# A residual addition, the spreading of the first condition weights and the split of the first expert weights, moved to other places in a transformer block

## The edit

In `attention`, when another group follows, the sixth step's `x2_tile(g, 5)` goes ahead of the last two of four `queries_rope` calls. In `absorb_weights`, VectorE copies the condition weights of the first four batches of group 0 and ScalarE those of the last four, after its own last copies. The high and low parts of the first two slices of the first expert's W1 are made at the end of `routing` instead of at the start of `experts`; the tiles `w1h` and `w1l` are given the addresses that `experts` uses for them, and in `experts` the two semaphores are only raised by two.

```diff
--- before.py
+++ after.py
@@ -100,14 +100,14 @@
     return last
 
 
-def spread_weights(nc, K, dve, g, batches):
+def spread_weights(nc, K, dve, g, batches, copy=None):
 
     for j in batches:
         h, n = j % 2, j // 2
         rows = slice(h * C, (h + 1) * C)
         s = dve.value_load(K["subj"][0:1, bass.ds(g * GB + j, 1)], min_val=0, max_val=NSUB - 1)
-        nc.vector.tensor_copy(K["wblk"][rows, n, rows], K["wsub"][rows, bass.ds(s, 1), :].squeeze(1)
-                              ).then_inc(K.sems["wblk_ready"], 1)
+        (copy or nc.vector.tensor_copy)(K["wblk"][rows, n, rows], K["wsub"][rows, bass.ds(s, 1), :].squeeze(1)
+                                        ).then_inc(K.sems["wblk_ready"], 1)
 
 
 def absorb_weights(nc, K, A, W):
@@ -223,6 +223,8 @@
             nc.scalar.copy(W["WBh"][:, :, :, :],
                            wb[:, :, :].unsqueeze(2).to_broadcast([P, 2, 2, DR])).then_inc(s_hi, 1)
             nc.scalar.copy(K["fside"][:, :], fside[:, :]).then_inc(s_hi, 1)
+            act.wait_ge(zeroed, 3)
+            spread_weights(nc, K, act, 0, range(GB // 2, GB), nc.scalar.copy)
 
         @block.gpsimd
         def _(pool):
@@ -270,7 +272,7 @@
                     nc.vector.tensor_scalar(K["sel"][:, :], K["subj"][:, :], K.parts["row"][0:2 * LOW, :], None,
                                             ALU.is_equal).then_inc(zeroed, 1)
                     dve.wait_ge(zeroed, 3)
-                    spread_weights(nc, K, dve, 0, range(GB))
+                    spread_weights(nc, K, dve, 0, range(GB // 2))
             dve.wait_ge(sum_mm, 1)
             nc.vector.tensor_copy(K["colsum"][:, :], bank_t["k"][:, 0:4].rearrange("p (i two) -> p i two", two=2)[:, :, 0])
 
@@ -803,9 +805,12 @@
                 mix_lo(g, 6)
                 if more:
                     keys_rope(g + 1)
-                    for u in range(UB):
+                    for u in range(2):
                         queries_rope(g + 1, u)
                 x2_tile(g, 5)
+                if more:
+                    for u in range(2, UB):
+                        queries_rope(g + 1, u)
                 x2_tile(g, 6)
                 if more:
                     less_max(g + 1, 0)
@@ -1239,6 +1244,10 @@
                                         value[:, mine, :].unsqueeze(3).to_broadcast([P, NT, NV, NCH]),
                                         ALU.mult).then_inc(S["row_ready"], 1)
 
+            for k in range(2):
+                pool.wait_ge(S["wt_hi"], TC + k + 1)
+                nc.gpsimd.tensor_tensor(K["w1l"][:, k, :, :], pair0_tiles(K)[0][:, :, k, :],
+                                        K["w1h"][:, k, :, :].bitcast(F32), ALU.subtract).then_inc(S["wt_lo"], 1)
             for k in range(4):
                 pool.wait_ge(fl_out[k], 16 * (NT // 4))
             pool.wait_ge(S["list_ev"], 1)
@@ -1293,6 +1302,9 @@
             logits(NG - 1)
             for n in range(EARLY * NPAIR + 1, NT):
                 back_tile(n)
+            act.wait_ge(K.sems["pair0_in"], 32)
+            for k in range(2):
+                nc.scalar.copy(K["w1h"][:, k, :, :], pair0_tiles(K)[0][:, :, k, :]).then_inc(S["wt_hi"], 1)
             for i in range(TC):
                 copy(K["xh"][:, 0, i, :], bank_t[i][:, :], "xt_mm", NG * TC + i + 1, "xt_hi")
 
@@ -1660,6 +1672,8 @@
         rows = K["rows"]
         xh, xl = K["xh"], K["xl"]
 
+        sb("w1_parts", [P, 2, 2, TC, P])
+        w1h, w1l = K["w1h"], K["w1l"]
         w1_raw, w2_raw = sb("w1_raw", [P, PAIRS - 1, TC, PAIR, P]), sb("w2_raw", [P, PAIRS - 1, PAIR, T])
         w1_pair0, w2_pair0 = pair0_tiles(K)
 
@@ -1669,7 +1683,6 @@
         def w2_at(pair, chunk):
             return w2_pair0[:, chunk, :] if isinstance(pair, int) and pair == 0 else w2_raw[:, pair - 1, chunk, :]
 
-        w1h, w1l = sb("w1h", [P, 2, TC, P], F32R), sb("w1l", [P, 2, TC, P], F32R)
         w2h, w2l = sb("w2h", [P, HELD, T], F32R), sb("w2l", [P, HELD, T], F32R)
         hid = sb("hid", [P, HELD, BT])
         hh, hl = sb("hh", [P, HELD, BT], F32R), sb("hl", [P, HELD, BT], F32R)
@@ -1794,8 +1807,7 @@
                 pool.sem_inc(waited[0], 2)
                 pool.sem_inc(waited[1], 1)
                 pool.dma_start(no_rows[:, :], A["bg"].rearrange("(o e) -> o e", o=1)).then_inc(S["scattered"], 16)
-                w1_low(0, 0, 0, 0, 0)
-                w1_low(1, 1, 0, 0, 1)
+                pool.sem_inc(S["w1_lo"], 2)
                 w2_low(0, 0, 0, 0, 0)
                 one(0, 0, (0, 1, 0), (0, 0, 1))
                 one(1, 1, (0, 1, 1), (0, 1, 0))
@@ -1862,8 +1874,7 @@
                                          scale=R["gate"][:, bass.ds(b * CH + c, 1)]).then_inc(S["y_ev"], 1)
 
             def first():
-                w1_high(0, 0, 0, 0, 0)
-                w1_high(1, 1, 0, 0, 1)
+                act.sem_inc(S["w1_hi"], 2)
                 w2_high(0, 0, 0, 0, 0)
                 one(0, 0, (0, 1, 0), (0, 0, 1))
                 one(1, 1, (0, 1, 1), (0, 1, 0))
@@ -2113,6 +2124,8 @@
             K[name + "_at"] = nc.sbuf_base
             K[name] = ctx.enter_context(nc.sbuf_tensor(name, [P, 2, TC, BT], F32R))
         K["pair0"] = K["stage"]
+        for k, name in enumerate(("w1h", "w1l")):
+            K[name] = nc.alloc_sbuf_tensor_at(name, [P, 2, TC, P], F32R, offset=nc.sbuf_base + k * 2 * TC * P * 4)
         routing(nc, K, A, out, flat, R)
         experts(nc, K, A, out, flat, R)
```

## What the kernel has to compute

```python
def reference(x, itok_B_0_7, fside_8xS_0, itok_B_0_6, ...):
    cond = einsum('bct,bcd->bdt', x, weights[itok_B_0_7]) + fside[itok_B_0_7][:, :, None]
    # attention on cond: 16 heads, 128 latent and 64 rotary features, causal
    h = cond @ WA + bA;  kv_lat, q_lat = split(h)
    kRt, qRt = rope(h @ WB + bB), rope(h @ WC + bC)
    attn = softmax(mask(scores(q_lat @ WUQ, kv_lat @ WUK, qRt, kRt)))
    x = x + (attn @ (kv_lat @ WUV)) @ WZ + bZ
    # linear layer with adapters, then the experts
    flat = x @ W.T + scaling * (x @ A[i].T) @ Bm[i].T
    logits = flat @ Wg + bg;  probs = softmax(top2(logits))
    for e in range(4):                      # the 1024 best tokens of each expert
        h = gelu(flat[sel] @ W1[e], exact)
        out[sel] += (h @ W2[e]) * p
    return x + out
```

## Baseline

| what | value |
|---|---|
| median of 3 runs | 1873.96 us (1873.61 to 1876.39) |
| profiled execution, its own time | 1876.52 us |
| span of that profile | 1874.7 us |
| TensorE (PE) matmuls busy | 1797.6 us, 96% |
| TensorE weight loads (PEld) busy | 1425.3 us, 76% |
| VectorE (DVE) busy | 925.5 us, 49% |
| GpSimd (POOL) busy | 702.7 us, 37% |
| ScalarE (ACT) busy | 630.2 us, 34% |
| mean granted TensorE clock | 0.982 of full speed |

### Its profile

How to read it: one execution, slowest core, us unless ns; L and a number is a source line. 1 busy time by engine, 2 the same in 40 slices (tenths; PEclk the granted TensorE clock), 3 DMA queues, 4 the chain that set the end, 5 groups by cost and what they waited for, 6 DMA issues and landing times. The chain is left out here.

```text
span 1874.7 us, 29070 instructions
## 1 busy us (share of the span) xinstructions
PE 1797.6 (96%) x10656; PEld 1425.3 (76%) x10656; DVE 925.5 (49%) x1579; ACT 630.2 (34%) x1092; POOL 702.7 (37%) x526
## 2 busy tenths in 40 slices
PE   6799999999999999999999997999999999999997
PEld 4577777777777777777787776888888888888886
DVE  3565767566566656656423683242424233333332
ACT  4333333333333333333223112333333333333332
POOL 1231323123132312313000034565757575757564
PEclk9999999999999999999999998999999999999999
DMA  7000102010010102002123115033304230522011
GB/s 265 23 1 23 46 7 62 7 61 3 29 40 6 63 7 63 1 29 51 45 96 113 56 68 191 23 79 111 78 0 112 90 67 0 134 90 45 0 23 23
DMA packets 68795, 104.49 MB, mean 56 GB/s; under 512 B 12528, under 2 KB 29680, under 8 KB 68720
## 3 DMA queue, kind: packets, MB, share of 16 engines
q1 hardware_dynamic: 53568, 76.85, 12.3%
q0 software_dynamic: 7200, 16.78, 5.0%
q10 hardware_dynamic: 7952, 9.73, 1.4%
HBM read 78.18 MB, written 25.17 MB: 55 GB/s over the span
## 5 line engine op out<-in xcount | busy, mean ns | idle before, releaser
L1911 DVE CAST hh<-hid 128x512 fp32r<-128x512 f32 x128 | 95.5, 746 | 437.5 <-ACT hid L1838 437.5
L1754 POOL TENSOR_TENSOR w1l<-w_raw,w1h 128x512 fp32r<-128x512 f32 x112 | 185.0, 1652 | 146.7 <-ACT w1h L1830 146.6
L464 POOL TENSOR_TENSOR prob<-prob,rinv 128x512 f32<-128x512 f32 x64 | 66.7, 1043 | 436.2 <-DVE rinv L724 436.2
L97 PE MATMUL bank_o<-Mh,mix_h 128*128 128x512 f32 x512 | 210.2, 411 | 17.9 <-DVE x_res L731 16.5
L97 PE MATMUL e_h<-xh,w1h 128*128 (+1 forms) x512 | 201.0, 393 | 5.9 <-POOL w1l L1754 5.9
L99 PE MATMUL bank_o<-Mh,mix_l 128*128 128x512 f32 x512 | 203.6, 398 | 0.0
L98 PE MATMUL bank_o<-Ml,mix_h 128*128 128x512 f32 x512 | 203.5, 398 | 0.0
L97 PE MATMUL e_y<-w2h,hh 128*128 128x512 f32 x512 | 200.8, 392 | 1.5 <-DVE hl L1913 1.1
L98 PE MATMUL e_h<-xl,w1h 128*128 (+1 forms) x512 | 200.0, 391 | 0.0
L99 PE MATMUL e_h<-xh,w1l 128*128 (+1 forms) x512 | 200.0, 391 | 0.0
L99 PE MATMUL e_y<-w2h,hl 128*128 128x512 f32 x512 | 199.4, 389 | 0.0
(11 more groups left out here) (309 smaller groups left out, 3525.4 us busy)
## 6 DMA issues: line engine op xcount, KB each, us to landing
w_raw<-in_W_dram SPq DMA_DIRECT2D x56, 512.0 KB, 4.2
stage<-in_x_dram SPq DMA_DIRECT2D x8, 1024.0 KB, 6.0
x_res<-in_x_dram SPq DMA_DIRECT2D x32, 256.0 KB, 2.7
out_dram<-x_res SPq DMA_DIRECT2D x32, 256.0 KB, 2.0
flat_dram<-flat_sb ACTq DMA_DIRECT2D x32, 256.0 KB, 2.0
rows<-out_dram SPq DMA_DIRECT2D x4, 1024.0 KB, 5.3
stage<-in_W_dram SPq DMA_DIRECT2D x8, 512.0 KB, 5.2
x_res<-out_dram SPq DMA_DIRECT2D x3, 1024.0 KB, 5.1
```

The costliest lines, as they stand in the source:

```text
L97: nc.tensor.matmul(out, ah, bh, start=start and n == 0, stop=False)
L464: nc.gpsimd.tensor_tensor(prob[:, i % 2, :, :], prob[:, i % 2, :, :], rinv[:, :].unsqueeze(2).to_broadcast([P, HB, C]), ALU.mult).then_inc ...
L1754: nc.gpsimd.tensor_tensor(w1l[:, k, :, :], w1_at(pair, chunk), w1h[:, k, :, :].bitcast(F32), ALU.subtract).then_inc(S["w1_lo"], 1)
L1911: nc.vector.tensor_copy(hh[:, k, :], hid[:, k, :]).then_inc(S["h_hi"], 1)
```

## Forecast, written ahead of the run

TensorE was taken to bound the kernel nearly everywhere. Savings of 15.4 + 10.2 + 2.8 + 1.0 = 29.4 us, cut to 28 for dips that stay or reappear, gave 1846 us, between 1841 and 1856.

## Measured

The edit saved 1.7% of the run time.

The changed kernel takes 1843.07 us (median of 4 runs, 1842.45 to 1844.19), against 1874.36 us (4 runs, 1873.61 to 1876.39) before: 31.3 us less, a ratio of 0.9832 with a 95% interval of 0.9815 to 0.9849. Sums from the traces are to be held against 34.1, not against 31.3. Each kernel has one profiled execution, and executions of one kernel differ by some 3 us, so the number of clock dips read from a trace is that of one execution.

A forecast was written before the change was run, and what follows sets the result against it.

The forecast's parts named there:

- the waits on x_res would go whole: Attention: with the sixth step's addition two query turns earlier, TensorE's seven waits of 2.2 us vanish, 15.4 us off.
- the clock dips hung on the stalls: Attention: clock dips of 1.7 us follow six of seven stalls; most of these 10.2 us go with the stalls.
- some dips would stay or turn up elsewhere: Allowance for clock dips, 1.7 us each, that remain or appear elsewhere: 28 us off instead of 29.4.
- sharing the first weight copies between VectorE and ScalarE: Kernel start: four of eight weight copies on ScalarE let VectorE end 3.0 us sooner; 2.8 us off.
- just in time: Kernel start: ScalarE, free at 39.0 us, would finish its four weight copies just when needed.
- splitting the first expert weights in routing: Experts' start: 1.25 us of TensorE's 5.6 us wait for w1l falls away; net 1.0 us off.
- held up as feared: Routing: the low parts made there may delay the row gather by 0.3 us.
- The strongest way to the other side: Attention: later third and fourth query turns delay the next group's scores, dips stay, 1877 us; slower had chance 0.01.

## Looking back

### Why the prediction was right

The prediction was 1846 us, between 1841 and 1856; the time is 1843.07. The main cause of the 31.3 us is that the sixth step's addition to x_res no longer comes late: with this alone moved, the kernel took 1850.27 us against 1875.02, a ratio of 0.9869, 24.8 us. Before, it had been 2.2 us late for TensorE in each of seven groups, and behind six of these stalls the granted clock fell. In the traces that is 15.6 us of waits and 10.2 us of clock dips.

- That the waits on x_res would go whole, 15.4 us, because the addition two turns sooner would end near 173.6 and be asked for at 175.6. Right: the waits fell from 16.5 to 0.9 us, and in the new trace, in which the first scores come 3.4 us sooner, the addition ended at 170.1 and the next step began at 172.25, 2.1 us later. One turn sooner would have done as well (1844.5 us), three would have brought 15.0 us of waits back at another place (1868.11 us).
- That the clock dips hung on the stalls, 10.2 us. Right, and the point on which the size of the forecast rests: all six went. The test was the way back. With the addition made late again by seven extra VectorE operations, and nothing else of the old order put back, the waits (16.2 us) and the dips (10.2 us) were those of the kernel before, and the time came to 1872.84 us, a ratio of 0.9985 [0.9975, 0.9994] to it. With six such operations, and stalls of 1.5 instead of 2.2 us, the trace had no dip in the groups and the time was 1857.39 us.
- That some dips would stay or turn up elsewhere, for which 1.4 us were kept back. None did inside the groups. Around the switch from attention to routing 5.15 us went to the clock before and 3.4 after, which is the 1.7 us by which that stretch is shorter and which the sum did not have. It is not shown to be a gain: with the addition alone moved, 5.1 us were lost there.
- That sharing the first weight copies between VectorE and ScalarE would take off 2.8 us. The first scores came 3.4 us sooner (the wait on bias_sel fell by 3.6), ScalarE ending at 41.62 and VectorE at 43.08, so ScalarE was not just in time but had 1.5 us to spare. Alone, however, this part gave a ratio of 0.9995 [0.9986, 1.0004]: in its trace the stalls grew by 0.9 us and a seventh group dipped (1.7 us). The sum treated the parts as if they added, and with the stalls in place this part did not show. With the stalls gone the same part was worth 6.4 and 4.1 us by the medians of two pairs of kernels, which leave open anything from about 0 to 10 us.
- That splitting the first expert weights in routing would take off 1.0 us net. From ScalarE's last copy of a projected tile (1128.34 before, 1096.43 after) to the first expert matmul (1147.41, 1114.12) it is 19.07 - 17.69 = 1.4 us less, and to the first product of the second layer 2.1. The gather of the experts' rows was held up as feared, by 0.5 instead of 0.3 us: it was issued 5.14 us after that copy instead of 4.68 (1101.57 - 1096.43 and 1133.02 - 1128.34). That this part alone makes the kernel faster is argued from these rows and not shown: its own run gave 0.9994 [0.9985, 1.0003].
- The strongest way to the other side was that the later query turns would hold up the next scores, 1877 us. It did not come about: the fourth turn's addition began at 173.90 and the scores at 178.23.

The closeness is in part luck. The terms sum to 29.4 us, and the two traces are 34.1 us apart: 1.7 of the 4.7 us between are the switch to routing, 1.1 the experts' start, 1.0 the open rest of the loop, 0.6 the first block. The medians are only 31.3 us apart, because the profiled execution of before, from which the prediction took its waits and its six dips, was 2.2 us slower than its median.

What stays open is the remaining 1.0 us of the group loop, why the stalls grew when only the start was moved, and what decides which group goes without a dip.

### What to carry to other kernels

A short stall of TensorE can cost nearly twice its length when the granted clock falls behind it, so look at the clock of the windows after each repeated stall before pricing its removal: here 15.6 us of waits carried 10.2 us of dips. In engines that run in program order, place an instruction so that its inputs are ready when its turn comes and it is done when it is asked for; one turn too far moved a stall of 2.1 us to another consumer. And time small parts with the large repeated stall removed: beside it a gain of 3.4 us drowned in stalls and dips that come and go (0.9995).

### What the runs showed of the hardware

**The clock fell only behind the longer stalls.** In kernels that differ only in extra VectorE operations, and in one profiled execution each, stalls of 0.7 and 1.5 us once in a group brought no dip, those of 2.2 us a dip in six of seven groups, and those of 2.9 us in all seven, two of them twice as costly (3.4 us for 1.7). A stall of 2.1 us at another place in the group brought dips in four of seven. A stall of the same length had a dip or not from group to group: of the seven stalls of 2.2 us the second had none in the kernel before, and the third had none in the kernel with only the experts' split moved, whose attention code is the same. In a dip the 512-column matmuls started 0.43 us apart (179.38, 179.81, 180.24 in the trace of before), otherwise 0.227 (nine starts from 173.16 to 175.20 in the one after): the levels of 1.2 and 2.4 GHz. In the first group of the kernel before the starts slowed 1.2 us behind the end of the stall (177.83 to 179.06), not in it. The Trainium skill, "TensorE: Matmul & The Clock Gate", section "Wait — 56ns, not 53.3ns?", gives 426.7 and 215.7 ns for these; the trace agrees at the lower level and has about 11 ns more at the upper.

**Small VectorE operations waited for a GpSimd subtraction.** While GpSimd made the two low parts in routing (1098.11 to 1100.64), VectorE's additions of eight columns took 1.24 and 1.19 us. In the kernel before, without the subtractions, the same two took:

```profile
1130.13 0.16 DVE L1489 TENSOR_TENSOR tokf<-listed 128x8 f32<-128x8 f32 x1
1130.32 0.17 DVE L1490 TENSOR_TENSOR slot_gate<-tokf,listed 128x8 f32<-128x8 f32 x1
```

By the Trainium skill, "SBUF — State Buffer", section "🔬 SBUF: two separate sides", these engines share a pair of ports under an exclusive lock that is held for a whole instruction, which a VectorE operation with two inputs in SBUF needs when the GpSimd operation reads SBUF. The trace agrees, as each of the two additions was stretched to about the 1.26 us of one subtraction (2.53 for two).
